# Evacuating the second product through ScalarE and GpSimd, two banks at a time, and pairing the rows of a running maximum and minimum

**Profile.** One profiled execution on the slowest core, in us unless ns is written; L12 is line 12 of the kernel. 1 busy time (PEld: TensorE's weight loads), 2 busy tenths in 40 slices (PEclk: granted clock), 3 DMA queues, 4 the chain that ended last, 5 costly groups with the idle time before them and its releaser, 6 DMA issues.

```text
span 1689.3 us, 30242 instructions; the slowest of 8 cores (1671.3 to 1689.3 us)
## 1 busy us (share of the span) xinstructions
PE 1480.4 (88%) x7416; PEld 667.0 (39%) x7416; DVE 1331.1 (79%) x2593; ACT 920.8 (55%) x1396; POOL 434.9 (26%) x803
## 2 busy tenths in 40 slices
PE   5799999899988676579989989999989989999986
PEld 2444444444434343224434434434434434434332
DVE  1257676577767579989989989989989989989954
ACT  5255555466654469965545545545545545546533
POOL 0112121212222123322324323323324323311101
PEclk9999999999999799979999999999999999999998
DMA  8876776546656754430101201201201201101101
GB/s 278 260 224 172 228 242 214 207 152 210 209 179 202 261 186 156 157 125 1 72 5 51 74 2 51 75 2 51 75 1 51 76 1 50 51 5 47 50 26 50
DMA packets 54717, 191.30 MB, mean 113 GB/s; under 512 B 6800, under 2 KB 6800, under 8 KB 54032
## 3 DMA queue, kind: packets, MB, share of 16 engines
q1 hardware_dynamic: 45840, 160.00, 29.5%
q0 software_dynamic: 8704, 29.37, 4.5%
HBM read 143.20 MB, written 46.14 MB: 112 GB/s over the span
## 4 chain that ended last, share of the span: by engine, by line
DVE 36%; PE 26%; issue 22%; ACT 6%; DMA 5%; DVEq 3%; POOL 1%; SPq 1%; ACTq 0%; POOLq 0%
DVE F_y L1138 7%; PE bank L773 6%; DVE F_y L1148 6%; DVE F_u L1220 4%; PE bank L618 4%; PE bank L556 4%; PE bank L737 3%; DVE F_Mn L1169 3%; PE bank L567 3%; PE bank L602 3%; DMA Wst<-w1t 2%; ACT F_g L1463 2%; DVE F_hs L1128 2%; DVE F_bst L1245 2%; ACT W2st L1435 2%
## 5 line engine op out<-in xcount | busy, mean ns | idle before, releaser
L773 PE MATMUL bank<-W2q,F_g 128*128 128x512 fp8e4 x2048 | 493.5, 383 | 50.6 <-DVE F_xt L1235 32.6
L737 PE MATMUL bank<-F_xq,W1q 128*128 128x512 bf16 x2048 | 493.6, 385 | 33.2 <-DVE F_hs L1128 33.2
L773 PEld LDWEIGHTS bank<-W2q,F_g 128*128 128x128 bf16 x2048 | 198.3, 98 | 311.3 <-issue 92.1
L737 PEld LDWEIGHTS bank<-F_xq,W1q 128*128 128x128 fp8e4 x2048 | 201.9, 100 | 289.9 <-issue 64.2
L1463 ACT ACTIVATE F_g<-F_y,cbc 128x512 bf16<-128x512 f32 x256 | 183.8, 718 | 234.7 <-DVE F_y L1148 234.7
L1451 ACT ACTIVATE F_y<-F_hs,taps 128x512 f32<-128x512 f32 x256 | 184.0, 719 | 162.7 <-DVE F_hs L1128 83.6
L1128 DVE TENSOR_TENSOR F_hs<-bank,F_m 128x512 f32<-128x512 f32 x256 | 176.7, 690 | 62.8 <-PE bank L737 48.5
L1625 POOL COPY F_carry<-F_hs 128x2 f32<-128x2 f32 x224 | 147.5, 658 | 204.6 <-DVE F_hs L1128 204.6
L1148 DVE SCALAR_TENSOR_TENSOR F_y<-F_hs,taps,F_y 128x512 f32<-128x512 f32 (+1 forms) x256 | 191.9, 749 | 0.9
L1138 DVE SCALAR_TENSOR_TENSOR F_y<-F_hs,taps,F_y 128x512 f32<-128x512 f32 (+1 forms) x256 | 190.8, 745 | 0.0
L1619 POOL COPY F_hs<-F_carry 128x2 f32<-128x2 f32 x256 | 112.6, 441 | 291.7 <-DVE F_y L1148 291.6
(11 more groups left out here) (138 smaller groups left out, 1424.7 us busy)
## 6 DMA issues: line engine op xcount, KB each, us to landing
Wst<-w1t SPq DMA_DIRECT2D x57, 512.0 KB, 8.3
xr<-x SPq DMA_DIRECT2D x32, 512.0 KB, 5.2
s_xln<-xln POOLq DMA_DIRECT2D x32, 512.0 KB, 3.7
W2st<-w2t SPq DMA_DIRECT2D x32, 512.0 KB, 3.7
F_xt<-s_xln SPq DMA_DIRECT2D x32, 512.0 KB, 3.9
out<-F_xt SPq DMA_DIRECT2D x32, 512.0 KB, 2.9
xTst<-xt SPq DMA_DIRECT2D x24, 512.0 KB, 7.1
Wst<-w2t SPq DMA_DIRECT2D x23, 512.0 KB, 7.6
```

Source lines behind the costliest of these rows:

```text
L737: mm = pe.matmul(out=B[4 + n % 3][:].rearrange("p (j t) -> p j t", t=128), lhsT=W1q[:, s // 8, e8, (s % 8) * 128:(s % 8 + 1) * 128], rhs=F ...
L773: return pe.matmul(out=B[i][:], lhsT=g[:, cs, t0:t0 + 128], rhs=W2q[:, cs, (i % 2) * 512:(i % 2 + 1) * 512], start=(cs == 0), stop=(cs == ...
```

**Timings so far.**

- median of 3 runs: 1691.23 us (1685.8 to 1707.89)
- profiled execution: 1690.85 us, span 1689.3 us (cores 1671.3 to 1689.3 us)
- busy, whole span: TensorE 1480.4 us (88%), VectorE 1331.1 (79%), ScalarE 920.8 (55%), GpSimd 434.9 (26%)
- busy, 1150 to 1500 us: TensorE 324.38 us, VectorE 324.54, ScalarE 186.22, GpSimd 112.23
- granted TensorE clock, 1150 to 1500 us: 0.99

**Computes.**

```python
def layer(x, Wq, bq, Wk, bk, Wv, bv, w1, conv_w, conv_b, w2):   # x: 16 x 2048 x 1024, f32
    q, k, v = x @ Wq.T + bq, x @ Wk.T + bk, x @ Wv.T + bv
    scores = where(j > i, -inf, q @ k.T / 32)
    x = layernorm(x + softmax(scores, axis=-2) @ v)

    # bit-linear: tokens to int8 by their largest magnitude, weights to -1, 0, 1
    h = bit_linear(x, w1)                      # 1024 -> 4096
    h = silu(depthwise_conv1d(h, conv_w) + conv_b)   # 3 taps along the tokens
    return layernorm(x + bit_linear(h, w2))    # 4096 -> 1024
# bit_linear(x, w): s = 127 / max|x| per token; round(x*s)/s times ternary(w)/scale
```

**Change tried.** The last four channel groups of the second product (steps 14 and 15 of a half) are run bank by bank: step 14 finishes banks 0 and 1, step 15 banks 2 and 3. Step 14 so waits for the integers of step 15 too. Step 0 of the next half goes bank by bank as well. A full bank is no longer emptied by one VectorE instruction that scales and adds: ScalarE scales it into a new SBUF tile `F_o`, which frees the bank, and GpSimd adds `F_o` to `F_xt`. The statistics and the normalisation behind it come one to two slots later. The tiles `F_xt` are four, not six. The maximum and the minimum are taken over two channel groups by one instruction of 2 x 512 elements, every second slot, and their two rows are joined at the end of a chunk.

```diff
--- before.py
+++ after.py
@@ -175,8 +175,8 @@
     F_xq = [ar.put(f"F_xq{i}", [128, 4, ECH, 128], BF16) for i in range(2)]
     F_m1 = [ar.put(f"F_m1_{i}", [128, 512], F32) for i in range(2)]
     F_hs = [ar.put(f"F_hs{i}", [128, 514], F32) for i in range(3)]
-    F_Mx = ar.put("F_Mx", [128, 512], BF16)
-    F_Mn = ar.put("F_Mn", [128, 512], BF16)
+    F_Mx = ar.put("F_Mx", [128, 2, 512], BF16)
+    F_Mn = ar.put("F_Mn", [128, 2, 512], BF16)
     F_A = ar.put("F_A", [128, 512], BF16)
     ar = area(64, 80)
     F_y = [ar.put(f"F_y{i}", [128, 512], F32) for i in range(3)]
@@ -198,9 +198,10 @@
     F_g = [ar.put(f"F_g{i}", [128, HCH, 512], BF16) for i in range(2)]
     ar = area(146, 162)
     W2st = [ar.put(f"W2st{i}", [128, E], F32) for i in range(4)]
-    NXT = 6
+    NXT = 4
     ar = area(176, 200)
     F_xt = [ar.put(f"F_xt{i}", [128, E], F32) for i in range(NXT)]
+    F_o = [ar.put(f"F_o{i}", [128, 512], F32) for i in range(4)]
     ar = Region(mem, bvb_end - 4 * KB, bvb_end)
     m1diag = [ar.put(f"m1diag{i}", [128, 4, 128], F32) for i in range(2)]
 
@@ -270,7 +271,7 @@
     A_done = signal("A_done"); A_tr = signal("A_tr")
     amax_done = signal("amax_done"); clip_done = signal("clip_done")
     rec_done = signal("rec_done"); diag_done = signal("diag_done")
-    osc_done = signal("osc_done"); sbc_mm = signal("sbc_mm")
+    evac_done = signal("evac_done"); osc_done = signal("osc_done"); sbc_mm = signal("sbc_mm")
     sbc_done = signal("sbc_done")
     u8_done = signal("u8_done"); gq_done = signal("gq_done")
     w2_mm = signal("w2_mm"); acc_mm = signal("acc_mm")
@@ -376,7 +377,7 @@
             pe.wait_ge(xqstg_done, 2 * a + 2)
 
     LAG = 6
-    NSLOT = NS + LAG + 2 * 16 + 4
+    NSLOT = NS + LAG + 2 * 16 + 7
     W2_SLOT = 1
 
     def w2_step_of(n):
@@ -393,7 +394,7 @@
 
     def w2_count(c, cs):
 
-        return 30 * c + 15 + cs // 2 + 1
+        return 28 * c + 14 + cs // 2 + 1
 
 
     def sync_program(sp):
@@ -774,23 +775,35 @@
                                  rhs=W2q[:, cs, (i % 2) * 512:(i % 2 + 1) * 512],
                                  start=(cs == 0), stop=(cs == HCH - 1))
 
-            if kk < 15:
+            def bank_free(i):
+                if c or half:
+                    pe.wait_ge(evac_done, 4 * (2 * c + half - 1) + i + 1)
+                else:
+                    pe.wait_ge(carry_init, 4)
+                    pe.wait_ge(m1b_done, 2)
+                    pe.wait_ge(mwb_done, 2)
+                    pe.wait_ge(exp_done, NB * NSC)
+
+            if kk == 0:
+                for i in range(4):
+                    bank_free(i)
+                    product(i, 0)
+                    mm = product(i, 1)
+                mm.then_inc(w2_mm, 1)
+            elif kk < 14:
                 for cs in (2 * kk, 2 * kk + 1):
                     for i in range(4):
-                        if cs == 0:
-                            if c or half:
-                                pe.wait_ge(res_done, 4 * (2 * c + half - 1) + i + 1)
-                            else:
-                                pe.wait_ge(carry_init, 4)
-                                pe.wait_ge(m1b_done, 2)
-                                pe.wait_ge(mwb_done, 2)
-                                pe.wait_ge(exp_done, NB * NSC)
                         mm = product(i, cs)
                 mm.then_inc(w2_mm, 1)
             else:
-                for i in range(4):
-                    product(i, HCH - 2)
-                    product(i, HCH - 1).then_inc(acc_mm, 1)
+                if kk == 14:
+                    pe.wait_ge(gq_done, HCH * c + k + 2)
+                    if c == 0 and half == 0:
+                        pe.wait_ge(w2q_done, HCH)
+                for i in (0, 1) if kk == 14 else (2, 3):
+                    for cs in range(HCH - 4, HCH):
+                        mm = product(i, cs)
+                    mm.then_inc(acc_mm, 1)
 
         pe.wait_ge(exp_done, NB * NSC)
         pe.wait_ge(xq0_done, 1)
@@ -1152,30 +1165,36 @@
 
         def maxmin(n):
             c, s = divmod(n, HCH)
-            if s == 0:
+            if s % 2 == 0 or s == 1:
                 return
             g = F_g[c % 2]
             dve.wait_ge(g_done, n + 1)
-            if s == 1:
+            if s == 3:
                 if c:
                     dve.wait_ge(A_done, c)
-                mx, mn = g[:, 0, :], g[:, 0, :]
+                mx, mn = g[:, 0:2, :], g[:, 0:2, :]
             else:
-                dve.wait_ge(mx_done, 31 * c + s - 1)
-                dve.wait_ge(mn_done, 31 * c + s - 1)
+                dve.wait_ge(mx_done, 16 * c + s // 2 - 1)
+                dve.wait_ge(mn_done, 16 * c + s // 2 - 1)
                 mx, mn = F_Mx[:], F_Mn[:]
-            dve.tensor_tensor(out=F_Mx[:], in0=mx, in1=g[:, s, :], op=ALU.max
+            dve.tensor_tensor(out=F_Mx[:], in0=mx, in1=g[:, s - 1:s + 1, :], op=ALU.max
                               ).then_inc(mx_done, 1)
-            dve.tensor_tensor(out=F_Mn[:], in0=mn, in1=g[:, s, :], op=ALU.min
+            dve.tensor_tensor(out=F_Mn[:], in0=mn, in1=g[:, s - 1:s + 1, :], op=ALU.min
                               ).then_inc(mn_done, 1)
 
         def absmax(c):
-            dve.wait_ge(mx_done, 31 * (c + 1))
-            dve.wait_ge(mn_done, 31 * (c + 1))
+            dve.wait_ge(mx_done, 16 * c + 15)
+            dve.tensor_tensor(out=F_Mx[:, 0, :], in0=F_Mx[:, 0, :], in1=F_Mx[:, 1, :],
+                              op=ALU.max).then_inc(mx_done, 1)
+            dve.wait_ge(mn_done, 16 * c + 15)
+            dve.tensor_tensor(out=F_Mn[:, 0, :], in0=F_Mn[:, 0, :], in1=F_Mn[:, 1, :],
+                              op=ALU.min).then_inc(mn_done, 1)
+            dve.wait_ge(mx_done, 16 * c + 16)
+            dve.wait_ge(mn_done, 16 * c + 16)
             if c:
                 dve.wait_ge(A_tr, c)
-            dve.scalar_tensor_tensor(out=F_A[:], in0=F_Mn[:], scalar=-1.0,
-                                     in1=F_Mx[:], op0=ALU.mult, op1=ALU.max
+            dve.scalar_tensor_tensor(out=F_A[:], in0=F_Mn[:, 0, :], scalar=-1.0,
+                                     in1=F_Mx[:, 0, :], op0=ALU.mult, op1=ALU.max
                                      ).then_inc(A_done, 1)
 
         def token_scales(c):
@@ -1203,7 +1222,7 @@
                 in1=F_rec[:].unsqueeze(2).to_broadcast([128, 4, 128]),
                 op=ALU.mult).then_inc(diag_done, 1)
             if c >= 2:
-                dve.wait_ge(res_done, 8 * (c - 1))
+                dve.wait_ge(evac_done, 8 * (c - 1))
             dve.tensor_scalar(out=F_osc[c % 2][:], in0=F_clip[:],
                               scalar1=mwb[:, 1:2], scalar2=1.0 / 127.0,
                               op0=ALU.mult, op1=ALU.mult).then_inc(osc_done, 1)
@@ -1224,19 +1243,6 @@
                 .to_broadcast([128, 2, 256]),
                 op=ALU.mult).then_inc(u8_done, 1)
 
-        def residual(c, half, i):
-            j = 4 * c + 2 * half + i // 2
-            h = slice((i % 2) * 512, (i % 2 + 1) * 512)
-            xt = F_xt[j % NXT]
-            dve.wait_ge(acc_mm, 4 * (2 * c + half) + i + 1)
-            dve.wait_ge(osc_done, c + 1)
-            dve.wait_ge(xt_in[j % NXT], 16 * (j // NXT + 1))
-            t = 2 * half + i // 2
-            dve.scalar_tensor_tensor(out=xt[:, h], in0=B[i][:],
-                                     scalar=F_osc[c % 2][:, t:t + 1],
-                                     in1=xt[:, h], op0=ALU.mult, op1=ALU.add
-                                     ).then_inc(res_done, 1)
-
         def ln2_stats(j):
             if j:
                 dve.wait_ge(mv_done, j)
@@ -1268,10 +1274,6 @@
         dve.wait_ge(m10_done, 1)
         first_carry(0)
         for n in range(NSLOT):
-            ev = evac_of(n)
-            if ev:
-                residual(*ev, 0)
-                residual(*ev, 1)
             if n < NS:
                 dequant(n)
             if n == 0:
@@ -1282,9 +1284,6 @@
                 unbias_xq(NJ - 2 + (n - 2) // 2)
             if n % 8 == 2 and n // 8 < 3:
                 first_carry(n // 8 + 1)
-            if ev:
-                residual(*ev, 2)
-                residual(*ev, 3)
             if 1 <= n <= NS:
                 left_tap(n - 1)
             if 2 <= n <= NS + 1:
@@ -1302,10 +1301,10 @@
                 clip_w2(n - 1 - W2_SLOT)
             if n % HCH == 16 and 0 < n // HCH < NC - 1:
                 spread_diag(n // HCH + 1)
-            for d in (1, 2):
+            for d in (2, 4):
                 ev = evac_of(n - d)
                 if ev:
-                    ln2_stats(4 * ev[0] + 2 * ev[1] + d - 1)
+                    ln2_stats(4 * ev[0] + 2 * ev[1] + d // 2 - 1)
 
     def scalar_program(act):
         def cast_w(i):
@@ -1456,7 +1455,7 @@
             c, s = divmod(n, HCH)
             act.wait_ge(tap2_done, n + 1)
             if c >= 2:
-                if s < 30:
+                if s < 28:
                     act.wait_ge(w2_mm, w2_count(c - 2, s))
                 else:
```

(42 more changed lines are left out.)

**After the run.** The kernel now needs 3.0% more time.

The changed kernel took 1747.42 us (median of 4 runs, 1739.75 to 1749.91) against 1692.64 us before (median of 4): ratio 1.0303, 95% interval 1.0226 to 1.038. It is slower by 3.0%.

The account below looks back on a forecast made before the run. TensorE was taken to bound the steady part at 3.45 us a slot. Gains of 24 us at half ends and perhaps 10 us of cast waits, less some 3 us in the tail, made about 30 us less: 1661 us (1632 to 1686).

Parts of the forecast that it names:

- what moves to an idle engine was taken as free: VectorE loses four evacuations of 0.74 us a half, cutting TensorE's waits for casts; GpSimd's adds cost only some 3 us at the end.
- the tail: In the last tile, after the steady part: one more engine there costs some 3 us.
- the sentence on the way to slower: GpSimd's adds, 2 us or more, hold edge copies for ScalarE's centre tap: 3 us a half, about 1730 us; chance 0.05.
- the shorter maximum and minimum moves little by itself; it gives VectorE slack: In the steady slots: two instructions of 0.42 us a slot get shorter, with little effect because TensorE bounds the kernel.
- the stall at the end of a half: TensorE's wait for the evacuation plus slower matmuls after it: 3.7 us an end on average, 55 us over fifteen.
- the new waits: At each half's end, about 1.1 us for step 15's integers and about 1 us for bank 2: about 2.1 us replaces 3.7.
- less pressure on VectorE: With four evacuations a half gone from VectorE, part of 6.0 us of waits for casts goes: perhaps 10 us in all.
- The evacuation's wait: At a half's end, banks 2 and 3 are scaled only after ScalarE's cast, so TensorE waits about 1 us for bank 2.
- the earlier need of step 14: At a half's end, step 14 needs step 15's integers one slot earlier, so TensorE waits about 1.1 us for the cast.
- fewer slow matmuls: In the steady part, short stalls should slow the matmuls behind them less often; no separate size given.

**Why the prediction was wrong.**

I had forecast 1661 us (1632 to 1686); the changed kernel took 1747.42 us, against 1692.64 before. The steady part, in which both products run in every slot, took 877.6 us before and 931.1 us after: 53.5 us more.

**The main cause: GpSimd's 64 residual adds, about 44 us.** Put on VectorE they took the kernel from 1747.42 to 1699.74 us, and the steady part from 931.1 to 887.5 us. Each takes 1.26 to 1.78 us on GpSimd, and VectorE instructions with two inputs in SBUF that start meanwhile end only some 0.55 us after it: the longest quantising instruction took 1774 ns in the changed kernel, and 693 ns with the adds on VectorE. By this alone the 256 quantising instructions took 204.1 us, where they took 174.2 us before. That delay went on through ScalarE's cast to its copy of banks 2 and 3, for which TensorE waited 2.4 to 3.4 us. More than half of the 44 us, 25 us, then came as slower matmuls (granted clock 0.96 in the steady part, 0.99 with the adds on VectorE). This row of the changed kernel's trace (min/median/max ns) is the mark of it; a mean hides it:

```profile
L1239 DVE TENSOR_TENSOR F_u<-F_g,F_sbc x256: 666/684/1774, 738.4 to 1709.0; 128x512 int8<-128x512 bf16 x128
```

That it is the reading and not only GpSimd's being busy was shown on the old kernel: with useless adds on scratch tiles the steady part grew by 60.5 us, with memsets that kept GpSimd busy for longer by 15.3 us.

**The step that failed first: what moves to an idle engine was taken as free.** I counted that VectorE loses four instructions of 0.74 us a half, from which TensorE's waits for casts should fall and some 10 us be gained, and priced GpSimd's adds only for the tail (some 3 us) and in the sentence on the way to slower. TensorE's waits for casts rose instead, from 17.7 to 50.4 us. The sentence on the way to slower named late edge copies, which ScalarE's centre tap needs, and about 1730 us, at a chance of 0.05. The direction and nearly the size were those measured, but for the most part by luck, since it had the smaller part of the mechanism: late edge copies reach VectorE by the centre tap, and VectorE waited for that 8.5 us in the changed kernel's steady part and 0.7 us with the adds on VectorE. The price was there to be suspected: an add of 512 columns with two inputs takes 0.69 us on VectorE, and the Trainium skill (GPSIMD Engine Reference, Engine selection) gives GpSimd about twice the time for two-input operations; the trace has 1.26 us at least, 1.84 times.

**The step that failed second: "the shorter maximum and minimum moves little by itself; it gives VectorE slack".** The pairing of two channel groups in one maximum and minimum alone made the old kernel 1.37% slower (0.28 to 2.47), and within the changed one it cost 29 us. The mean per slot does fall, by 0.07 us, but in the slot with the pair both instructions stand ahead of the second tap, the quantising and the evacuation, all of which TensorE waits for. In the old kernel with the pairing TensorE's wait for the chunk's maxima rose from 0.51 to 1.98 us, for the evacuation's first bank from 0.95 to 1.49, for a cast from 0.74 to 1.15, and the matmuls after the longest wait took 3.16 us instead of 1.89.

**What was right in size: the stall at the end of a half and what replaces it.** I put 3.7 us an end for the old stall and 2.1 us for the new waits, 24 us in all, and 10 more from less pressure on VectorE. With the add on VectorE and the pairing undone the kernel took 1668.68 us, ratio 0.9877, and its steady part was 19.8 us shorter. The evacuation's wait was 0.79 us where I had about 1, and the earlier need of step 14 cost 1.07 us where I had 1.1, though only at every second end. (The forecast spread its 12.0 us of waits over five and a half ends of 2.4 us; the window has five.) The parts came out otherwise than summed. TensorE's waits for the evacuation fell by 22.2 us (32.6 to 10.4), but those for casts rose by 16.6 (17.7 to 34.3), where I had a gain of 10. TensorE was idle almost as long as before, and 18.4 of the 19.8 us are the same matmuls taking less time: the granted clock was 1.00 in the steady part, 0.98 before. I had named fewer slow matmuls as a source of gain, but not as nearly the whole of it. That the total came near 24 is partly luck.

**The tail** was no longer after the change (80.6 us against 82.0); the 3 us that I had added were not there.

What stays open: how the 44 us of the adds divide exactly. VectorE's 8.5 us of waiting for the centre tap against some 30 us more in the quantising instruction alone says that being held is the larger part, as the useless work beside the old kernel does (three quarters and one quarter). The four `F_xt` tiles and the three more slots were never measured by themselves; whatever they cost is inside the gain of 19.8 us and inside the 15.3 us of the memsets.

**What to carry to other kernels.**

Work on GpSimd that reads SBUF isn't hidden by GpSimd's idle time: ask which VectorE instructions with two SBUF inputs it will meet and who waits for them, and look at the longest instruction of a group, not its mean. Work that only writes isn't free either, where GpSimd has small copies that others wait for (memsets cost 15 us here). Where TensorE waits for another engine once a slot, an engine's instructions are priced by what stands behind them in that slot: joining two slots' work into one saves fixed cost and can delay each thing that follows. A wait of TensorE can cost twice, once as idle time and once in the matmuls behind it, so compare busy time as well as waits. A change of three parts is worth measuring in parts: here one gained 20 us under two that lost 73.

**What the runs showed of the hardware.**

- A VectorE instruction with two inputs in SBUF that started inside a GpSimd add ended some 0.55 us after it: 0.68 us became 1.75 to 1.77 us, for the maximum over 1024 bf16 columns as for the quantising. One that read a bank and one SBUF tile was not held (longest 693 ns), nor one with a single input (695 ns). Memsets on GpSimd, four a slot, held none (longest quantising instruction 699 ns).
- It goes the other way, too: the adds that started inside such a VectorE instruction (at 1268.14 and 1270.85 us in the changed kernel) took 1.55 and 1.78 us, not 1.26.
- 512 f32 columns: GpSimd's add 1.26 us undisturbed and up to 1.78 us, its memset 0.52 us (1.92 us for four in a row), VectorE's add 0.69 us, ScalarE's scaled copy out of a bank 0.68 us.
- The maximum over 1024 bf16 columns takes 0.69 us, over 512 0.42 us; start to start it is 0.60 and 0.34 us, so pairing saves 0.07 us per two.
- A wait of TensorE was followed by slower matmuls in some places and not in others. After waits of 3.40 us at 1274.62 us (changed kernel) and of 1.98 us at 1242.37 us (pairing alone) eight took 2.62 and 3.16 us, not 1.89. In the kernel before, four waits of 0.95, 0.28, 0.88 and 0.28 us in a row were followed by slower matmuls at 1247.77 us (eight in 2.83 us) and by none at 1311.78 us. Without the adds and the pairing, after single waits of 0.79 or 1.07 us, there were none.
